# The skipped code for true row maxima in softmax attention: 256 unrolled turns, or a pair of nested engine loops

**Profile.** How to read it: one execution, slowest core, us unless ns; L and a number is a source line. 1 busy time by engine, 2 the same in 40 slices (tenths; PEclk the granted TensorE clock), 3 DMA queues, 4 the chain that set the end, 5 groups by cost and what they waited for, 6 DMA issues and landing times.

```text
span 1457.9 us, 21093 instructions
## 1 busy us (share of the span) xinstructions
PE 1124.3 (77%) x7638; PEld 526.4 (36%) x7680; DVE 671.7 (46%) x2082; ACT 808.1 (55%) x1164; POOL 368.2 (25%) x375
## 2 busy tenths in 40 slices
PE   4459868886999899999888489577777777898920
PEld 3232222212222232222256356244445345565620
DVE  5733535354444433330266145566666553633422
ACT  4227858765688789989844255444343322455510
POOL 1101101011111101332021622243341253153255
PEclk8669989997899899999999789678787768898965
DMA  4430440331007500200012232000000001132322
GB/s 128 81 62 6 75 64 11 55 58 20 0 23 107 156 1 10 105 15 18 19 37 66 78 90 78 24 19 19 16 18 3 12 29 37 44 113 85 110 73 72
DMA packets 83426, 74.26 MB, mean 51 GB/s; under 512 B 11248, under 2 KB 77680, under 8 KB 82416
## 3 DMA queue, kind: packets, MB, share of 16 engines
q1 hardware_dynamic: 73824, 55.06, 17.1%
q0 software_dynamic: 8192, 16.79, 4.0%
q10 hardware_dynamic: 1296, 0.86, 0.2%
HBM read 39.26 MB, written 33.42 MB: 50 GB/s over the span
## 4 chain that ended last, share of the span: by engine, by line
PE 53%; DVE 19%; ACT 10%; issue 8%; POOL 2%; another core or an unknown queue 2%; DMA 1%; POOLq 0%; SPq 0%; ACTq 0%
PE ps L969 11%; PE ps L1613 9%; ACT attn_probs L1206 8%; PE ps L956 5%; PE ps L1639 4%; PE ps L574 4%; PE ps L1916 3%; PE ps L865 2%; PE ps L1625 2%; POOL moe_back L1558 2%; PE ps L1876 2%; PE ps L1364 1%; PE ps L1603 1%; PE ps L1840 1%
## 5 line engine op out<-in xcount | busy, mean ns | idle before, releaser
L1206 ACT ACTIVATE attn_probs<-ps 128x1024 f32<-128x1024 f32 x512 | 486.9, 1067 | 135.9 <-PE ps L956 135.9
L969 PE MATMUL ps<-attn_probs,attn_v 128*9 128x512 f32 x2048 | 280.4, 621 | 13.6 <-DVE mix_xt L781 7.6
L1548 POOL DMA_INDIRECT slots<-moe_xr,moe_slot x128 | 124.1, 970 | 226.2 <-ACT attn_probs L1206 106.3
L956 PE MATMUL ps<-stack 50*128 50x512 bf16 x1024 | 169.1, 397 | 12.6 <-DVE ps L1161 7.0
L1558 POOL DMA_INDIRECT moe_back<-results,moe_slot x128 | 122.9, 960 | 145.4 <-PE ps L1603 103.0
L1613 PE MATMUL ps<-stack,lin_scores 128*128 x312 | 157.4, 628 | 0.0
L956 PEld LDWEIGHTS ps<-stack 50*128 50x128 bf16 x1024 | 33.5, 95 | 257.1 <-ACT attn_probs L1206 214.5
L1714 ACT ACTIVATE lin_scores<-ps 128x256 f32<-128x256 f32 x156 | 59.3, 383 | 111.1 <-PE ps L1613 104.3
L1687 DVE TENSOR_TENSOR lin_scores<-ps,lin_scores 128x256 f32<-128x256 f32 x156 | 59.1, 419 | 110.0 <-ACT lin_scores L1714 101.9
L1639 PE MATMUL ps<-stack,lin_scores 128*128 x624 | 86.3, 282 | 25.7 <-ACT lin_heads_out L1727 19.6
L1639 PEld LDWEIGHTS ps<-stack,lin_scores 128*128 128x128 f32 x624 | 78.0, 196 | 27.8 <-issue 27.7
(11 more groups left out here) (237 smaller groups left out, 1666.6 us busy)
## 6 DMA issues: line engine op xcount, KB each, us to landing
stack<-qk_parts SPq DMA_DIRECT2D x48, 256.0 KB, 9.0
moe_gathered<-slots SPq DMA_DIRECT2D x76, 128.0 KB
results<-lin_heads_out SPq DMA_DIRECT2D x76, 128.0 KB
slots<-zeros SPq DMA_DIRECT2D x2, 2496.0 KB, 15.5
qk_parts<-moe_xr SPq DMA_DIRECT2D x32, 128.0 KB, 3.0
qk_parts<-moe_xr SPq DMA_DIRECT2D x16, 192.0 KB, 2.8
stack<-in_expert_w SPq DMA_DIRECT2D x1, 3072.0 KB, 11.3
x<-in_x SPq DMA_DIRECT2D x8, 256.0 KB, 8.1
```

What stands on the lines that cost most here:

```text
L956: instruction = T.matmul(k.ps[:, SCORE_BANKS[i % 3][s], :], d.stack[b % 2][rows, 1, pair, kt * P:(kt + 1) * P], d.stack[b % 2][rows, 0, pa ...
L969: instruction = T.matmul(k.ps[32 * j:32 * j + VW, PV_BANK, :], d.v[:, b % 2, kt, HPG * group + j, :], d.probs[:, n % A_PROBS, j * BANK:(j ...
L1206: A.activation(d.probs[:, n % A_PROBS, 2 * e * BANK:2 * (e + 1) * BANK], k.ps[:, banks[0]:banks[1] + 1, :].rearrange("p a n -> p (a n)"), ...
L1548: G.indirect_dma_start(out=k.dram["slots"][half], out_offset=bass.IndirectOffsetOnAxis(ap=d.slot[:, s, at, c:c + 1], axis=0), in_=d.xr[:, ...
```

**Old kernel.**

- median of three runs: 1461.03 us (1458.62 to 1465.34)
- profiled execution, its own time: 1459.85 us
- profiled execution, span: 1457.9 us
- instructions recorded: 21093
- TensorE matmul busy: 1124.3 us (77%)
- ScalarE busy: 808.1 us (55%)
- VectorE busy: 671.7 us (46%)
- exponentials, L1206 on ScalarE: 486.9 us, idle before them 135.9 us
- share of the chain that ended last: PE 53%, DVE 19%, ACT 10%, issue 8%
- queue q8, of kind instruction: 74 packets, 1.21 MB
- queue q14, of kind instruction: 40 packets, 0.33 MB
- mean granted TensorE clock: 0.858

**Task.**

```python
# six layers on x of (4, 1024, 128): mix, softmax attention, mix, experts, linear attention, experts
def _L0_attn_ref(x, qkv_w, qkv_b, proj_w, proj_b):
    ...                                     # 16 heads of 8, rotary q and k
    attn = jnp.einsum('bhqd,bhkd->bhqk', q, k) * scale
    attn = jax.nn.softmax(attn, axis=-1)
    out = jnp.einsum('bhqk,bhkd->bhqd', attn, v)
    ...
    return out @ proj_w.T + proj_b
```

**Modification.** The 256 unrolled turns per batch become two nested loops of the engine (8 pairs of heads, 8 tiles of queries) around four turns. [...] The semaphores of the turns are counted to one and cleared, instead of counted up. The code is there four times on each engine, once per batch, as before.

```diff
-TRUE_TURNS = [(pair, qt, s, half) for pair in range(PAIRS) for qt in range(TPB) for s in range(2)
-              for half in range(HALVES)]
+def true_operands(d):
+    keys = d.roped[:, :, :].rearrange("p s n -> p (s n)").bitcast(BF16)
+    return keys[:, 0:SEQ], keys[:, SEQ:SEQ + P]
 
 
 def pe_true_maxima(T, k, b):
-    d = k.attn
-    T.wait_ge(k.a_stack_in[b % 2], STACK_IN * (b // 2 + 1))
+
+    keys, queries = true_operands(k.attn)
     if k.true_after[b][AUX]:
         T.wait_ge(k.free[AUX], k.true_after[b][AUX])
-    for i, (pair, qt, s, half) in enumerate(TRUE_TURNS):
-        rows = slice(s * STACK, s * STACK + QK_ROWS)
-        if i:
-            T.wait_ge(k.true_reduced[b], i)
-        T.matmul(k.ps[:, AUX, :], d.stack[b % 2][rows, 0, pair, qt * P:(qt + 1) * P],
-                 d.stack[b % 2][rows, 1, pair, half * BANK:(half + 1) * BANK], start=True,
-                 stop=True).then_inc(k.true_scored[b], 1)
-    T.wait_ge(k.true_reduced[b], len(TRUE_TURNS) + 1)
+    with T.Fori(0, PAIRS):
+        with T.Fori(0, TPB):
+            T.wait_ge(k.true_laid, 1)
+            T.sem_clear(k.true_laid)
+            for s in range(2):
+                rows = slice(s * STACK, s * STACK + QK_ROWS)
+                for half in range(HALVES):
+                    T.matmul(k.ps[:, AUX, :], queries[rows, :], keys[rows, half * BANK:(half + 1) * BANK], start=True,
+                             stop=True).then_inc(k.true_scored, 1)
+                    T.wait_ge(k.true_reduced, 1)
+                    T.sem_clear(k.true_reduced)
+    T.sem_inc(k.true_scored, 1)
+    T.wait_ge(k.true_done[b], 1)
 
 
 def dve_true_maxima(V, k, b):
+
     d = k.attn
-    for i, (pair, qt, s, half) in enumerate(TRUE_TURNS):
-        V.wait_ge(k.true_scored[b], i + 1)
-        V.tensor_reduce(d.half_max[:, 2 * pair + s, qt, half:half + 1], k.ps[:, AUX, :], AX_X,
-                        ALU.max).then_inc(k.true_reduced[b], 1)
-    V.wait_ge(k.true_reduced[b], len(TRUE_TURNS))
+    keys, queries = true_operands(d)
+    tops = d.half_max[:, :, :, :].rearrange("p h q k -> p (h q k)")
+    V.wait_ge(k.a_stack_in[b % 2], STACK_IN * (b // 2 + 1))
+    with V.Fori(0, PAIRS) as pair:
+        with V.Fori(0, TPB) as qt:
+            for s in range(2):
+                rows = slice(s * STACK, s * STACK + QK_ROWS)
+                laid = [d.stack[b % 2][rows, qk, :, :].rearrange("p r t -> p (r t)") for qk in range(2)]
+                V.tensor_copy(queries[rows, :], laid[0][:, bass.ds(pair * SEQ + qt * P, P)])
+                instruction = V.tensor_copy(keys[rows, :], laid[1][:, bass.ds(pair * SEQ, SEQ)])
+            instruction.then_inc(k.true_laid, 1)
+            for s in range(2):
+                for half in range(HALVES):
+                    V.wait_ge(k.true_scored, 1)
+                    V.sem_clear(k.true_scored)
+                    at = pair * (2 * TPB * HALVES) + qt * HALVES
+                    V.tensor_reduce(tops[:, s * TPB * HALVES + half:][:, bass.ds(at, 1)], k.ps[:, AUX, :], AX_X,
+                                    ALU.max).then_inc(k.true_reduced, 1)
+    V.wait_ge(k.true_scored, 1)
+    V.sem_clear(k.true_scored)
     V.tensor_reduce(d.neg_max[:, :, :].rearrange("p h q -> p (h q)"),
                     d.half_max[:, :, :, :].rearrange("p h q k -> p (h q) k"), AX_X, ALU.max,
-                    negate=True).then_inc(k.true_reduced[b], 1)
-    V.wait_ge(k.true_reduced[b], len(TRUE_TURNS) + 1)
+                    negate=True).then_inc(k.true_done[b], 1)
+    V.wait_ge(k.true_done[b], 1)
...
-        k.true_scored, k.true_reduced = signals("true_scored", BATCH), signals("true_reduced", BATCH)
+        k.true_scored, k.true_reduced = signal("true_scored"), signal("true_reduced")
+        k.true_laid = signal("true_laid")
+        k.true_done = signals("true_done", BATCH)
```

**Predicted.** ScalarE's exponentials were taken to set the pace in batches 1 to 3, VectorE to be later in batch 0. Gains 5 + 7 + 7 + 1.5 = 20.5 us, less 2: 1461 - 18.5, about 1442 us, range 1434 to 1456 us.

**Outcome.** The edit saved 2.7% of the run time.

The kernel after takes 1422.86 us (median of four runs, 1419.41 to 1425.96) against 1463.18 us before (median of four, 1458.62 to 1465.34; the first three of them gave the 1461.03 us above). The ratio is 0.9731, 95% interval 0.9699 to 0.9763: faster by 2.7%, or 40 us between the medians.

A forecast was written before the change was run, and what follows sets the result against it.

The forecast's parts named there:

- the stalls were the far jump and not the flag's load: TensorE ahead of L905: most of 27.6 us is fetching the jump's target; if the flag's load instead, 1461 or 1464 us.
- the stalls lay on the path through ScalarE: Batches 1 to 3: the stalls starve ScalarE, whose exponentials set the pace, idle 9.89, 10.69 and 4.59 us.
- 1.5 to 2 us of each stall would stay: At each batch's flag: flag, register load and branch themselves still cost 1.5 to 2 us of TensorE's stall.
- the shortest stall, 3.26 us: TensorE ahead of L905 in the last batch: bounds from above what flag, register load and branch cost by themselves.
- about 1 us for usual idle time: ScalarE ahead of the exponentials, batches 1 to 3: about 1 us of each idle time is usual.
- 7, 7 and 1.5: ScalarE's idle time at the jumps: batches 1 and 2 give back about 7 us each, batch 3 about 1.5 us.
- The 2 us held back because work behind ScalarE may not close up: Behind ScalarE: 2 us taken off the 20.5 us sum, as work there may not all close up.
- Batch 0, 5 us: Batch 0's jump: VectorE is the later engine, idle 12.92 us; moving it and TensorE up gives about 5 us.
- a forecast of 18.5 us: Whole kernel: total gain, the 20.5 us sum over four batches less 2 us, from 1461 to about 1442 us.

**Why the prediction was right in its cause and wrong in its size.**

The main cause of the measured outcome: with 256 unrolled turns under the flag, the target of the taken branch wasn't at hand, and each engine stood at the branch until instructions for it had been fetched. TensorE's four branches took 3.5 to 10.4 us each before and 0.22 us each after. With the 256 turns put back behind the new loops on both engines, never run, the kernel took 1458.35 us, the old time (ratio 1.001, 0.9978 to 1.0042).

- **That the stalls were the far jump and not the flag's load: right.** The load into a register took 0.30 to 0.50 us in both kernels; only the branch changed. Turns put back on TensorE alone took the packets of instruction queue q8 from 66 to 74, those put back on VectorE alone took q14 from 33 to 39, each without the other. In batch 3's stall of the kernel before, one packet on each of these two queues was all the traffic. The Trainium skill, Runtime: NRT & Kernel Launch, section on instruction fetch mechanics, says that a taken branch to a target outside the two pages that the sequencer holds forces a DMA fetch of the target page. The added packets agree with that fetch; how many pages an engine holds no run here shows.
- **That the stalls lay on the path through ScalarE: right.** In batches 1, 2 and 3 its idle time ahead of the next exponentials fell by 9.5, 10.3 and 3.4 us.
- **That 1.5 to 2 us of each stall would stay: wrong, and this is the step that failed.** I took the shortest stall, 3.26 us, as a bound for the fixed part and guessed about half of it as fixed. The runs show 0.22 us for the branch, and flag load, register work and check (0.31 + 0.15 + 0.02 us) end while TensorE's queue still has matmuls: ahead of L905 it stood 0.5 us or less. I had also taken off about 1 us for usual idle time, of which 0.42 and 0.35 us were seen in batches 1 and 2. So the jumps of batches 1, 2 and 3 gave 9.5, 10.3 and 3.4 us where 7, 7 and 1.5 were forecast. In batches 1 and 2 that is more than the 8.3 and 8.9 us by which TensorE's standing fell: 1.2 us of each goes with TensorE's clock, which was granted at 0.50 behind the stall before and at 1.00 there after (from L905 to the next exponential 2.88 and 1.67 us).
- **The 2 us held back because work behind ScalarE may not close up: wrong.** It closed up, and 3.5 us more came away from the jumps, which I had not counted. Of them 2.8 us came between the jumps of batches 1 and 2, where the lead of the kernel after grew from 16.24 to 19.04 us. The same 729 matmuls there were busy 109.0 us before, at a mean granted clock of 0.94, and 106.7 us after, at 0.96. For one, the eight matmuls of L969 just ahead of batch 2's jump took 1.90 us before and 1.04 us after. That all of this lay on the path isn't shown.
- **Batch 0, 5 us: right in kind, low.** The first exponential starts 7.15 us earlier. VectorE itself gained 13.8 us there, and 6.6 us of that were given back: TensorE now waits 11.5 us for the row maxima's transfers, where it used to wait 7.0 us for VectorE.

Terms, by the starts of the exponentials: 7.15 us in batch 0, 9.5, 10.3 and 3.4 us at the jumps of batches 1 to 3, and 3.5 us in between and behind (-0.4 + 2.8 + 0.4 + 0.7) make 33.9 us, as the spans have it, against a forecast of 18.5 us. The medians differ by 40 us: the profiled execution of the kernel after was the slowest of its four (1425.96 us), and that of before lay below its median (1459.85 against 1463.18 us). Of the four executions after, the slowest had the lowest mean granted clock, 0.868, and the fastest, 1419.41 us, the highest, 0.880. Which of the two causes the other, and why executions of one kernel differ by 6 us and more, stays open.

What the prediction didn't see is that VectorE's jump was as dear as TensorE's in batches 1 to 3, hidden behind it. With far code on VectorE alone it stood 10.5, 12.5 and 3.3 us there; with far code on TensorE alone, that engine stood 10.1, 12.7 and 3.2 us. With VectorE's far code alone put back the kernel took 1453.67 us; with TensorE's alone, 1461.2 us. Each undoes most of the gain, so the gain is not a sum of two parts. Shortening TensorE's skipped code alone leaves the first of these kernels, at 0.9949 of the time before (0.9925 to 0.9973), some 4 to 11 us faster; shortening VectorE's alone leaves the second, with no gain that shows (1.0015, 0.9983 to 1.0048).

**What to carry to other kernels.**

Code that never runs can still cost: here four jumps over 256 unrolled turns, on two engines each, cost 40 us of 1463. Look for an engine that idles on "issue" ahead of the first instruction behind a branch, and for a long branch in the view of that source line; then shorten the skipped code on every engine that jumps, since a parallel stall on another engine hides and then keeps the loss. If the code can't be shortened, keep bulk transfers away from the jump: with the 256 turns put back on both engines, holding the stack's transfers until after the jump took the kernel from 1458.35 to 1444.24 us.

**What the runs showed of the hardware that was not expected.**

- The length of a far jump depends on the traffic: TensorE's branch took 3.3 to 4.1 us with no bulk transfer under way, and 7.3 to 12.9 us while the stack's transfers of 256 KB were landing. With these transfers held back it fell from 12.6 and 12.9 us to 3.3 and 3.5 us.
- On TensorE a jump over 64 turns cost 0.2 to 0.35 us in three of four cases and 1.84 us in the fourth; over 256 turns it cost at least 3.3 us in all sixteen. Where between 64 and 256 turns the stall sets in wasn't tried.
- TensorE's record of the branch holds the stall (8.2 us at the median), VectorE's does not: its branch shows 0.06 us with far code too, and the stall appears as idle time ahead of the next instruction.
- A stall costs more than its length: after 8.8 us of standing TensorE's granted clock was 0.50 instead of the 1.00 of just before, and the next exponentials came 1.2 us later behind L905 than in the kernel where the clock stayed at 1.00.
- A transfer of 64 KB issued behind six of 256 KB took 11.6 us to land, and 1.7 us in the batch without them.
